# A new interleaving of a three-layer attention kernel, with 16 of 32 weight products on VectorE

### What does this kernel compute?

```python
# layer 0 (plain): q = x, k = v = context, 77 keys
scores = jnp.einsum('bhqd,bhkd->bhqk', qh, kh) / scale
scores = jnp.where(mask == 0, -1e9, scores)
m = jnp.max(scores, axis=-1, keepdims=True)
e = jnp.exp(scores - m) * mask            # the weight product
probs = e / (jnp.sum(e, axis=-1, keepdims=True) + 1e-09)
attn = jnp.einsum('bhqk,bhkd->bhqd', probs, vh)
x = layernorm(attn @ Wo.T + bo + residual) * ln_g + ln_b
...
# layer 1: pre-norm, causal self-attention with rope, cross-attention with rope, feed-forward
h = _ln(x, ln1_g, ln1_b)
x = x + (attn(rope(h @ sa_wq + sa_bq), rope(h @ sa_wk + sa_bk), h @ sa_wv + sa_bv, causal=True) @ sa_wo + sa_bo)
h = _ln(x, ln2_g, ln2_b)
x = x + (attn(rope(h @ ca_wq + ca_bq), rope(y @ ca_wk + ca_bk), y @ ca_wv + ca_bv) @ ca_wo + ca_bo)
h = _ln(x, ln3_g, ln3_b)
return x + (gelu(h @ fc1_w + fc1_b) @ fc2_w + fc2_b)
```

### What does the change do?

The tables and the string are replaced, and two waits are added. `WEIGHS` now gives 16 of 32 products to VectorE instead of 6. Item 2 is turned and split by GpSimd instead of VectorE. In `CUTS` four of 16 are TensorE's, as before, at other places. The streams keep their own order; only their merging differs. ScalarE waits, before it copies the first half of certain outputs, for the feed-forward result that used the same buffer, and TensorE waits, before the first product with the values of an item, until the values are written.

```diff
--- before.py
+++ after.py
@@ -147,17 +147,17 @@
 
 
 WEIGHS = (
-    ("pool", "dve", "pool", "dve", "dve", "pool", "pool", "dve"),
-    ("pool", "pool", "pool", "dve", "pool", "pool", "pool", "dve"),
-    ("pool", "pool", "pool", "pool", "pool", "pool", "pool", "pool"),
-    ("pool", "pool", "pool", "pool", "pool", "pool", "pool", "pool"),
+    ("pool", "dve", "pool", "dve", "pool", "dve", "pool", "dve"),
+    ("dve", "pool", "pool", "dve", "dve", "dve", "dve", "pool"),
+    ("pool", "dve", "dve", "dve", "dve", "dve", "pool", "pool"),
+    ("pool", "pool", "dve", "pool", "pool", "dve", "pool", "pool"),
 )
 
-TURNED_BY_DVE = (0, 2, 4)
+TURNED_BY_DVE = (0, 4)
 
 CUTS = (
-    "pool", "pe", "pe", "pool", "pool", "pool", "pool", "pe",
-    "pool", "pool", "pool", "pool", "pool", "pool", "pool", "pe",
+    "pool", "pe", "pool", "pool", "pool", "pe", "pool", "pool",
+    "pool", "pe", "pool", "pool", "pool", "pool", "pool", "pe",
 )
 
 
@@ -193,14 +193,14 @@
 
 
 TAKES = (
-    "pppppppppvMpMMppppMMMMMMMMMMMppppvpMMAMMMMMAMAMMAAAMAMAApAMAAAMpMMMpMAvpAMAAAMcMAMMpccAApAMAcAAccAAc"
-    "AMMAcAvMAAMMpcpMcApMAMcpMAMMAApcpMkAMcMAcAAMMcMAAAAcMMpMMMMMAAMMAMpAMpMAMMMcMMAMcMMAMMMMMcAAMMcAAMAp"
...
+    "pppppppppppppvppMMMMMMMMMMMMMMMMpMMppMMMMvMApAMMAAMAAAAAMpAAAMpApMMAAMMMAvAApMpMcAMccAMcMAccMpAAMAAA"
+    "AAMAAAcMMAMMcvcMMMpcpcApMMkApcMcpMcAAMAApcAAMAMAcAMMAMMMMppMMMAMkMMMMAMMMMAMpMAMAAMMAMMMcAMccMAMMcMA"
...
     "f"
 )
 
@@ -608,6 +608,8 @@
                     act.activation(e[0:keys, place % 2, 2 * u:2 * u + 2, 0:cols], ps_e[0:keys, E_AT[at] % E_RING, :, 0:cols],
                                    ACT.Exp).then_inc(e_done, 1)
                 if kind == "keep":
+                    if k == 0 and n >= RING and (n - RING) // B == CROSS:
+                        act.wait_ge(v_full, V_AT[PLACE[("fc2", n - RING, 0)]] + 1)
                     act.wait_ge(pv_done, pv_at(n, len(STEPS[a]) // 2 * (k + 1)))
                     act.activation(o_un[n % RING][:, k, :], ps_o[:, :], ACT.Copy).then_inc(o_copied, 1)
                 if kind == "turn_out":
@@ -880,6 +882,8 @@
                 if kind == "pv":
                     bank, i, kt = STEPS[a][k]
                     place = pv_at(n, k)
+                    if k == 0:
+                        pe.wait_ge(v_out, V_AT[PLACE[("v", n, 0)]] + 1)
                     if a == LAYER0:
 
                         so_far = [weigher(*divmod(i, 2 * len(CROSS_STEPS))) for i in range(2 * place + 2)]
```

More of the change, by code:

```diff
@@ L195 @@
 TAKES = (
-    "pppppppppvMpMMppppMMMMMMMMMMMppppvpMMAMMMMMAMAMMAAAMAMAApAMAAAMpMMMpMAvpAMAAAMcMAMMpccAApAMAcAAccAAc"
-    "AMMAcAvMAAMMpcpMcApMAMcpMAMMAApcpMkAMcMAcAAMMcMAAAAcMMpMMMMMAAMMAMpAMpMAMMMcMMAMcMMAMMMMMcAAMMcAAMAp"
[L198 to L203, removed]
+    "pppppppppppppvppMMMMMMMMMMMMMMMMpMMppMMMMvMApAMMAAMAAAAAMpAAAMpApMMAAMMMAvAApMpMcAMccAMcMAccMpAAMAAA"
+    "AAMAAAcMMAMMcvcMMMpcpcApMMkApcMcpMcAAMAApcAAMAMAcAMMAMMMMppMMMAMkMMMMAMMMMAMpMAMAAMMAMMMcAMccMAMMcMA"
+    "MMcpvMAMAApMpMMAMAMMAcMMMMAAMcAMAcMMMcMMpMMMMAMMAMAAMMcAMAMMpAAAMAAMpMAkcAMAAMMAAAAMAMMMAMcApcMMAAAM"
+    "AAMvAMAAMcAAApAMMMAAAAMAMcMAAAAApAMAMAAMAAAcMMpAMccpMMMAMAMpAMMAMMAAcAMAAMMAAMAMAAMMAMAMAAMAMAMAAMAM"
+    "AMAAAMMpMMMAAMMAMMAMMAMAMcAAMAAAAMMAcMApMAMAAMMAAAApMAAApAcvAvAcAAkAAMMAAAMAMMAAMAMMAMMAMAApMMMAAMAA"
+    "MMAMApMMAMAMMAMMMApcAAAMAMAMMAMAMMAAMMAMpMcAMApAMMAAAMMAMAMcAAMMAAAApMMMAMAMcMApAMcAAMAAAMAApAAMAAMA"
+    "MvApAAAAcAAApAcAAAMcAAAAAApAAAAAAAAAAAAAAMMAMpMMAMAAvMAAMMcMMpApcAAApApAcMMAAcApAAAMcAAMpAMMvcMMAMMA"
+    "MpcAAMpAAcMAMAcMAMpMAAApAcAApfMvAfcMMAMMAMcMAMAMAAAcMMAMAMcAAAAMcMAAfAAAfAAAAcAAccAAAAAAAcAccccfcfcf"
     "f"
```

### What does the profiler show before the change?

One profiled execution on the slowest core, in us unless ns is written; L12 is line 12 of the kernel. 1 busy time (PEld: TensorE's weight loads), 2 busy tenths in 40 slices (PEclk: granted clock), 3 DMA queues, 4 the chain that ended last, 5 costly groups with the idle time before them and its releaser, 6 DMA issues.

```text
span 471.0 us, 7795 instructions
## 1 busy us (share of the span) xinstructions
PE 373.8 (79%) x2864; PEld 196.6 (42%) x2864; DVE 311.9 (66%) x682; ACT 271.4 (58%) x379; POOL 222.4 (47%) x252
## 2 busy tenths in 40 slices
PE   3167987585579387999779996999889868899886
PEld 1044453242234144444344453545533534545354
DVE  3176879769979997978627971897741749181540
ACT  6863643156134421676745666566787868677642
POOL 8232677339549952556444644362654646010110
PEclk9577998689579867999979999999999999999999
DMA  6367330013103030030042003120121223100001
GB/s 194 111 182 246 90 109 13 0 49 123 34 6 100 1 98 2 6 102 1 15 125 68 1 1 106 33 77 9 40 66 21 64 59 100 26 19 6 22 1 45
DMA packets 36737, 27.96 MB, mean 59 GB/s; under 512 B 12495, under 2 KB 35727, under 8 KB 36444
## 3 DMA queue, kind: packets, MB, share of 16 engines
q1 hardware_dynamic: 36700, 27.47, 19.4%
HBM read 5.53 MB, written 1.05 MB: 14 GB/s over the span
## 4 chain that ended last, share of the span: by engine, by line
PE 41%; DVE 23%; ACT 14%; POOL 6%; DMA 6%; SPq 5%; issue 5%; ACTq 0%; DVEq 0%; POOLq 0%
PE ps_o L901 10%; DVE hat L668 8%; PE ps_v L842 7%; DVE negm L727 7%; PE ps_e L868 5%; ACT e L608 5%; SPq L428 4%; DMA q_flat<-m_tr 3%; PE ps_v L934 3%; PE ps_e L796 2%; DMA k_flat<-k 2%; PE ps_e L926 2%; PE ps_v L848 2%; PE ps_e L877 2%; PE ps_v L915 2%
## 5 line engine op out<-in xcount | busy, mean ns | idle before, releaser
L608 ACT ACTIVATE e<-ps_e 77x1024 f32<-77x1024 f32 (+2 forms) x192 | 148.9, 807 | 95.9 <-PE ps_e L868 41.0
L727 DVE TENSOR_REDUCE negm<-ps_v 128x6 f32<-128x462 f32 (+5 forms) x272 | 153.4, 614 | 61.3 <-PE ps_v L842 35.0
L901 PE MATMUL ps_o<-e,v_st 128*32 128x512 f32 (+3 forms) x768 | 83.2, 508 | 5.2 <-POOL e L531 1.9
L524 POOL TENSOR_TENSOR e<-e,weight_t 77x1024 f32<-77x1024 f32 x26 | 61.9, 2400 | 31.0 <-ACT e L608 31.0
L842 PE MATMUL ps_v<-k_flat,q_flat 125*128 125x512 bf16 (+3 forms) x256 | 63.3, 318 | 13.9 <-DVE negm L727 9.2
L531 POOL TENSOR_SCALAR_AFFINE_SELECT e<-e 128x256 f32<-128x256 f32 x96 | 39.7, 415 | 56.4 <-ACT e L608 55.6
L868 PE MATMUL ps_e<-q_flat,k_flat 128*128 128x512 bf16 (+3 forms) x256 | 55.4, 306 | 4.0 <-DMA q_flat<-m_tr 2.4
L668 DVE TENSOR_SCALAR hat<-res,mv,rstd 128x128 f32<-128x128 f32 x64 | 54.3, 908 | 3.0 <-POOL rstd L502 3.0
L367 POOL TENSOR_TENSOR rot<-rot,tab 128x512 f32<-128x512 f32 (+1 forms) x28 | 27.6, 1007 | 52.6 <-ACT rot L571 52.6
L502 POOL TENSOR_TENSOR rstd<-var,minus_half 128x4 f32<-128x4 f32 x16 | 16.7, 1043 | 64.3 <-DVE var L662 64.1
L848 PE MATMUL ps_v<-causal,ident 128*128 128x128 bf16 (+2 forms) x176 | 45.0, 256 | 0.0
(11 more groups left out here) (114 smaller groups left out, 539.0 us busy)
## 6 DMA issues: line engine op xcount, KB each, us to landing
q_flat<-q SPq DMA_DIRECT2D x108, 128.0 KB
k_flat<-k SPq DMA_DIRECT2D x36, 128.0 KB
kc_flat<-kc SPq DMA_DIRECT2D x72, 19.2 KB
w<-in_weights SPq DMA_DIRECT2D x1, 1088.0 KB, 5.5
h_tr<-in_x_t SPq DMA_DIRECT2D x4, 256.0 KB, 3.2
resb<-in_x SPq DMA_DIRECT2D x4, 256.0 KB, 4.8
tab<-in_rope SPq DMA_DIRECT2D x1, 1024.0 KB, 8.8
out<-res SPq DMA_DIRECT2D x4, 256.0 KB, 2.3
```

The costliest lines, as they stand in the source:

```text
L524: pool.tensor_tensor(both, both, weight_t[:, :].unsqueeze(1).broadcast_to([SK, 2, S]), ALU.mult)\
L608: act.activation(e[0:keys, place % 2, 2 * u:2 * u + 2, 0:cols], ps_e[0:keys, E_AT[at] % E_RING, :, 0:cols], ACT.Exp).then_inc(e_done, 1)
L727: dve.tensor_reduce(negm[n % RING][:, t, h:h + heads], src[:, 0:heads * keys].rearrange("p (h k) -> p h k", h=heads), AX_X, ALU.max, negat ...
L901: ins = pe.matmul(ps_o[32 * j:32 * j + 32, S - cols:S], v_st[n % RING][:, at_v:at_v + 32], e[:, place % 2, j, 0:cols], start=first, stop=l ...
```

### How fast was the old version?

| what | before |
|---|---|
| median of 3 runs | 474.27 us (470.84 to 475.09) |
| profiled execution: its time / its span | 472.73 / 471.0 us |
| TensorE matmul busy | 373.8 us (79%) |
| VectorE busy | 311.9 us (66%) |
| ScalarE busy | 271.4 us (58%) |
| GpSimd busy | 222.4 us (47%) |
| mean granted TensorE clock | 0.917 of full speed |
| weight products on GpSimd (L524) | 26, 61.9 us |
| weight products on VectorE (L700) | 6, 9.3 us |
| normalising on VectorE (L668) | 64, 54.3 us |
| score maxima on VectorE (L727) | 272, 153.4 us |

### What was predicted before the run?

VectorE was taken to bound the kernel where the weight products lie (60 to 180 us); -12 +7 -2 -3 gave about 10 us of gain, cut to 7 for collisions in the new order: 467 us, range 455 to 480.

### Did it help?

New time over old: 0.963, so faster.

The changed kernel takes 455.63 us (455.19 to 456.36, 4 runs) against 473.44 us (470.84 to 475.09, 4 runs): the ratio is 0.963, with a 95% interval of 0.9582 to 0.9679. The gain is 17.8 us, where 7 were forecast.

What follows compares the result with a forecast made beforehand.

Steps and rivals of the forecast that it cites:

- the first mechanism: VectorE's normalising in the plain attention: GpSimd's products hold it up; moving ten takes away 12.4 us, cancelling their 12.2 us.
- relief in proportion to the number of products: VectorE's normalising: if the excess follows GpSimd's product count, moving ten of 26 takes 12.4 us away.
- the 32.2 us excess: VectorE's 64 normalising instructions: 54.3 us taken, where 64 times the 0.346 us median would be 22.1 us.
- a product on VectorE: Ten weight products moved from GpSimd: 1.222 us each in the median, adding 12.2 us to VectorE.
- The 2 to 3 us for the item whose queries moved to GpSimd: Plain attention: splitting one item's queries on GpSimd saves VectorE some 2 to 3 us, an estimate.
- TensorE's wait for the products: Where the accumulation waits for the weighted tiles: shorter products take an estimated 3 us off.
- The two added waits, put at nothing: The two waits the change adds: they cost nothing that a busy engine would notice.
- a shuffle that may give back 3 us: New order of steps: it may collide elsewhere and give some gain back, so about 10 us became 7.
- The rival forecast, 481 us,: VectorE's added 12.2 us delay score maxima, half the relief is lost, order costs 3 us; slower by over 1%: chance 0.21.

### Why was the prediction wrong in size?

**The main cause.** The 32 weight products of the plain attention cost the kernel before 38 us of its time, and the changed kernel about 19 us, and this difference is the whole gain. It is shown by cutting the products to 2 of 512 columns: the old kernel then took 436.9 us (ratio 0.9202 to the kernel before) and the changed one 437.38 us (0.9217). The changed kernel itself is at 0.963, so its products cost 0.963 - 0.9217 = 4.1% of the old time, and the old ones 1 - 0.9202 = 8.0%. The rest of the change taken together (the new merging of the steps, the moved item, the new cuts and the two added waits) is worth nothing by itself that was measured: the two versions without products are 0.2% apart, with intervals of 0.6 to 0.7% to either side. A large part of what the products cost before is that they held up VectorE's normalising: 12 of GpSimd's 26 ran beside it, and none of 16 does in the changed kernel, where the normalising takes 24.7 us instead of 54.3.

**The direction and the first mechanism were right.** The prediction said that VectorE's normalising is held up by what GpSimd does at that moment, and that the ten moved products would be paid for by that relief. The trace before has four normalising instructions that took 8.70 us while GpSimd ran two products and then three operations of the rotation, and one such instruction takes 0.346 us in the median. With nothing changed but GpSimd waiting until the normalising is done, at six places, the old kernel took 467.27 us, 1.7% less, and the 64 instructions fell from 54.3 to 25.1 us. The Trainium skill (SBUF — State Buffer, section Who interferes with whom) says that a VectorE operation in a two-port mode, which `tensor_scalar` can enter, contends with GpSimd, and that the one issued second is blocked for the whole of the other's instruction. The trace agrees: the first of the four began at 155.59 us, just behind a product that GpSimd ran from 155.53 for 2.34 us, and took 2.36 us.

**The step that failed: relief in proportion to the number of products, and nothing from the order.** The prediction took ten of 26 products away and so ten of 26 parts of the 32.2 us excess, 12.4 us. The normalising lost 29.6 us (54.3 to 24.7), nearly all of the excess, though 16 products stayed on GpSimd. What it took goes with how many products run beside a normalising instruction, and that was 12 of 26 before. The new table in the old order left 5 and brought the normalising to 38.3 us, 16.0 us less, not far from the forecast 12.4. The new order with the old table left 4 and brought it to 37.3 us. Both together left none. The prediction put nothing down for what the order would do here.

**A term that was too small: a product on VectorE.** It was put at 1.222 us, ten at 12.2 us. The sixteen take 30.0 us now, 1.887 us each, so the change added 20.7 us. They read two tensors of SBUF and are themselves held by GpSimd: one took 3.69 us. In the sum for VectorE's busy time the errors went against each other: forecast -12.4 + 12.2 - 2.5 = about -3 us, measured -14.0 (311.9 to 297.9). The 2 to 3 us for the item whose queries moved to GpSimd were about right: these subtractions take VectorE 3.3 us less.

**A term with the wrong sign: TensorE's wait for the products.** The forecast took 3 us off where the products with the values wait for the weighted tiles, since a product on VectorE is shorter. That wait grew instead, from 5.3 us (5.1 for GpSimd's, 0.2 for VectorE's) to 10.8 us (1.0 and 9.8). The two added waits, put at nothing, weren't tried alone.

**The step that was missing: what the order does with the table.** The prediction saw the new order as a shuffle that may give back 3 us. With the old table the new order took 465.97 us (0.982), with the old order the new table took 471.15 us (0.992), and together they are at 0.963, some 1.1% more than the two alone add up to, by intervals that leave 0.9% of doubt. In the new order with the old table TensorE stood 33.4 us waiting for GpSimd's products; with the new table 1.0 us. So the order alone runs into GpSimd, which the table relieves. Why the table alone gains so little is not shown in full: the normalising was still at 38.3 us, but when GpSimd was also made to wait for it and it fell to 25.1 us, TensorE began to wait 12.9 us for GpSimd's products, where it had waited none, and the time was still 471.11 us.

**The granted clock does not explain it.** It rose from 0.917 to 0.939 in the profiled executions. But the old order with the new table ran at 0.92 to 0.945, about the changed kernel's 0.936 to 0.944, and still took 471.15 us.

**The rival forecast, 481 us,** said that the added products delay the score maxima. In the old order the new table gave only 0.8% in place of the 3.7% of the whole change, which may be that delay at work (it wasn't isolated), but even there the kernel didn't get slower.

**Luck.** The forecast gain of 7 us had the right sign although three terms of its sum were off: the relief was more than twice as large as forecast, the products on VectorE cost 20.7 us instead of 12.2, and TensorE's wait grew. Had the products been given away in the old order alone, the gain would have been the 0.8% that was measured there.

**What stays open.** Making GpSimd wait at the six places brings 8 us by itself, and how the other 10 divide between products that TensorE awaits and work of VectorE that moved is not settled: the parts don't add up, since these waits gained 1.7% with the old table and nothing with the new one, in the same order. The two added waits, the item that moved from VectorE to GpSimd and the new places of the diagonal cuts were in all runs of the new order and were not tried alone. About 3 us lie behind the plain attention, with and without products, and are the order's there; ahead of it, without products, the new order is 6.6 us later in the two profiled executions, which hides them in the total.

### What carries over to other kernels?

When an instruction of VectorE has a maximum many times its median, look at what GpSimd runs at that moment, work that stands ahead of it in the order and behind it. Count the operations that meet it, not all there are: here 12 of 26 did. A wait on GpSimd at those moments shows what the hold is worth, less what GpSimd's lateness costs. Before a cost is removed in one place, cut the whole kind of work to nothing once in both versions: the two numbers tell what is to be had, and whether an order is faster or only fits the work better. An engine assignment and an order of steps are one choice; half of it tried alone can look nearly worthless.

### What did the runs show of the hardware?

That a wait added to GpSimd makes a kernel 1.7% faster was expected only as one of two outcomes. Not expected was that a single VectorE instruction waits through more than one of GpSimd's: the longest normalising of the kernel before took 4.819 us, from 157.88 to 162.69 us, and GpSimd ran one product (2.34 us) and two multiplications of the rotation (2.48 us together) beside it, one right behind the other, and was done at 162.61 us. It got no turn between them. Between two products another one did get its turn: of the normalising instructions from 112.23 us on three took 2.37, 2.40 and 2.38 us, and each ended 0.08 us after a product of GpSimd's. What decides between the two is open. Nor was it expected how strongly VectorE's products with two inputs in SBUF suffer too: from 1.209 to 3.690 us for the same shape. The timeline of the kernel after, at the longest one:

```profile
58.73 2.37 POOL L524 TENSOR_TENSOR e<-e,weight_t 77x1024 f32<-77x1024 f32 x1 [2.48 <-ACT e L608]
...
59.60 3.69 DVE L702 TENSOR_TENSOR e<-e,weight_t 77x1024 f32<-77x1024 f32 x1 [0.46 <-ACT e L608]
...
61.05 1.15 POOL L377 TENSOR_TENSOR rot<-val,q 128x512 f32<-128x512 f32 x1
```

The product started at 59.60 us, while GpSimd ran its own until 61.10 us and a subtraction until 62.20 us, and ended at 63.29 us, 1.1 us after that, about the 1.209 us that such a product takes at least. So it seems to have done its work when GpSimd was done. The Trainium skill (SBUF — State Buffer, section Who interferes with whom) states that a VectorE instruction with two SBUF inputs contends with a GpSimd one that reads SBUF, and the trace agrees by these 3.69 us. The same section of the Trainium skill states that `tensor_reduce` never contends. The trace is in line with it, though these reductions read PSUM and so don't test one that reads SBUF: the 272 that find the maxima take at most 0.693 us, in the kernel before and in the one after alike.
